# Graph attention: ScalarE's copy of the head sums moved ahead of the exp, and its copy of the maximum row moved one tile earlier

## What was changed

In ScalarE's instruction stream, the copy of the previous head's sums now stands ahead of the first exp of a head, where it stood behind it. The copies of part 1 of the maximum row now stand behind the exp of tile 1 of a head, where they stood behind the exp of tile 2. TensorE's and VectorE's streams are the same as before.

```diff
                     for i in range(m):
                         if not (last and i + 3 >= m):
                             z(it, i + 3)
+                        if H > 1 and i % NG == 0 and not (isinstance(it, int) and it == 0 and i == 0):
+                            sums_copy(2 * it + i // NG - 1)
                         e(it, i)
                         first = isinstance(it, int) and it == 0
-                        if H > 1 and i % NG == 0 and not (first and i == 0):
-                            sums_copy(2 * it + i // NG - 1)
                         if i % NG == 4 and not last:
                             head_rows(n, it + 1, i // NG, 0)
-                        if H > 1 and i == 2 and not first:
+                        if H > 1 and i == 1 and not first:
                             head_rows(n, it, 1, 1)
-                        if i == NG + 2 and not last:
+                        if i == NG + 1 and not last:
                             head_rows(n, it + 1, 0, 1)
```

## The computation

```python
e = leaky_relu(al_s[src] + al_d[dst], 0.2)
m = segment_max(e, dst, num_segments=n)
w = exp(e - m[dst])
z = segment_sum(w, dst, num_segments=n)
out = segment_sum(h[src] * (w / z[dst])[:, :, None], dst, num_segments=n)
```

## The kernel as it stood

| | before |
|---|---|
| median of 3 runs | 2237.83 us (2237.53 to 2242.81) |
| profiled execution, its own time | 2237.83 us |
| span of its profile | 2236.1 us |
| TensorE matmul busy | 1972.1 us (88%) |
| VectorE busy | 1223.9 us (55%) |
| ScalarE busy | 832.5 us (37%) |
| mean granted TensorE clock | 0.945 |

### Profiler output for the unedited kernel

The page is one execution under the profiler, slowest core; times in us unless marked ns, Lnnn a source line. Parts: engine busy times, 40 slices in busy tenths (PEclk is TensorE's granted clock), DMA queues, the critical chain, the costliest instruction groups (busy, mean ns, idle before and its releaser), DMA issues.

```text
span 2236.1 us, 34648 instructions
## 1 busy us (share of the span) xinstructions
PE 1972.1 (88%) x11182; PEld 1711.6 (77%) x11183; DVE 1223.9 (55%) x2242; ACT 832.5 (37%) x1117; POOL 552.5 (25%) x538
## 2 busy tenths in 40 slices
PE   6988888989999989689999999986778769768798
PEld 6888886759999967479999999984447557656676
DVE  7841224454443655555556555543553488665796
ACT  2221222322222223225555555542322237531576
POOL 0004746630000066343443332103650000000000
PEclk9999999999999999889999999997999979889799
DMA  4555657744555487548787787866861012100111
GB/s 155 156 160 157 178 154 265 265 141 138 170 174 187 149 265 245 175 159 279 260 271 269 270 274 269 274 218 207 269 208 36 1 49 54 57 28 6 60 59 59
DMA packets 204058, 378.40 MB, mean 169 GB/s; under 512 B 18971, under 2 KB 174412, under 8 KB 203962
## 3 DMA queue, kind: packets, MB, share of 16 engines
q1 hardware_dynamic: 171306, 246.23, 34.1%
q0 software_dynamic: 31216, 128.89, 18.1%
q10 hardware_dynamic: 1440, 1.97, 0.2%
HBM read 288.68 MB, written 88.34 MB: 169 GB/s over the span
## 4 chain that ended last, share of the span: by engine, by line
PE 36%; DVE 8%; DMA 5%; issue 4%; ACT 3%; another core or an unknown queue 1%; POOL 1%; ACTq 0%; SPq 0%; DVEq 0%; POOLq 0%
PE ps L1766 20%; PE ps L1972 4%; PE ps L1937 3%; DMA arena<-in_L_gnn_W_rel 2%; PE ps L1795 2%; PE ps L1900 2%; PE ps L2008 1%; PE ps L1648 1%; DMA arena<-U,ix 1%; PE ps L1643 1%; DVE arena L1379 1%; POOL arena L513 1%; PE ps L1568 1%; DVE arena L1413 1%
## 5 line engine op out<-in xcount | busy, mean ns | idle before, releaser
L1766 PE MATMUL ps<-w_hi,hT_hi 128*128 128x384 f32 x2052 | 723.0, 352 | 45.9 <-issue 13.6
L1766 PE MATMUL ps<-w_hi,hT_lo 128*128 128x384 f32 x2052 | 696.9, 340 | 0.7 <-issue 0.7
L1766 PE MATMUL ps<-w_lo,hT_hi 128*128 128x384 f32 x2052 | 696.4, 339 | 0.4 <-issue 0.4
L1766 PEld LDWEIGHTS ps<-w_hi,hT_hi 128*128 128x128 f32 x2052 | 393.7, 192 | 56.9 <-issue 22.9
L1766 PEld LDWEIGHTS ps<-w_lo,hT_hi 128*128 128x128 f32 x2052 | 393.9, 192 | 1.2 <-issue 1.0
L1766 PEld LDWEIGHTS ps<-w_hi,hT_lo 128*128 128x128 f32 x2052 | 392.4, 191 | 0.9 <-issue 0.9
L513 POOL DMA_INDIRECT arena<-U,ix x252 | 271.9, 1079 | 481.6 <-DMA U<-arena 359.1
L599 ACT ACTIVATE arena<-ps 128x384 f32<-128x384 f32 x160 | 78.2, 491 | 457.1 <-PE ps L1766 404.1
L1648 PE MATMUL ps<-arena,onehot 128*128 128x512 f32 x504 | 197.2, 516 | 16.2 <-DMA arena<-U,ix 7.0
L923 DVE TENSOR_TENSOR w_lo<-arena,w_hi 128x2304 fp32r<-128x2304 f32 x45 | 114.9, 2555 | 128.3 <-ACT w_hi L592 109.3
L1648 PEld LDWEIGHTS ps<-arena,onehot 128*128 128x128 f32 x504 | 90.5, 197 | 95.2 <-issue 90.8
(11 more groups left out here) (260 smaller groups left out, 2968.9 us busy)
## 6 DMA issues: line engine op xcount, KB each, us to landing
arena<-in_L_gnn_W_rel SPq DMA_DIRECT2D x74, 1152.0 KB, 6.0
U<-arena SPq DMA_DIRECT2D x292, 192.0 KB
arena<-in_L_gnn_W SPq DMA_DIRECT2D x36, 1152.0 KB
U<-z SPq DMA_DIRECT2D x28, 864.0 KB
arena<-rows_d SPq DMA_DIRECT2D x42, 320.0 KB, 3.4
arena<-in_L_gnn_root SPq DMA_DIRECT2D x4, 1152.0 KB
arena<-U,ix POOLq DMA_INDIRECT x252
arena<-in_L_gnn_W_root SPq DMA_DIRECT2D x2, 1152.0 KB
```

The lines of the kernel that those rows point to most:

```text
L1766: ins = pe.matmul(acc, l, r[:, j, kt, :], start=(n == 0), stop=(n == 3 * KT - 1))
```

## Measured

| | before | after |
|---|---|---|
| median | 2238.74 us (2237.53 to 2242.81) | 2267.19 us (2256.78 to 2273.80) |
| profiled execution, its own time | 2237.83 us | 2265.1 us |
| span of its profile | 2236.1 us | 2263.3 us |
| TensorE matmul busy | 1972.1 us | 1970.9 us |
| mean granted TensorE clock | 0.945 | 0.947 |

A forecast was written before the change was run, and what follows sets the result against it. The prediction took TensorE to bound the 12- and 8-head attention stages. Delays of 11 us at head starts and 16 us at tile 2 made 27 us, less 3 us for existing gaps: 24 us slower, thus 2262 us, range 2249 to 2272.

The forecast's parts named there:

- TensorE is the limit there, and ScalarE has idle time: 12- and 8-head attention stages: in 20 us of the 12-head stage TensorE is busy 19.71 us, ScalarE 16.60.
- An exp issued behind a wait comes late by what is queued there: Attention stages: ScalarE's exps now stand behind two waits for TensorE; one late for TensorE costs its full delay.
- Head starts: At a head's start the first exp follows the sums' copy: about 0.6 us late at 18 places, 11 us.
- Tile 2: Relu and exp stand behind the maximum row's copy, so the product starts 1.0 us late at 16 places: 16 us.
- 3 us taken off: Deduction from the predicted 27 us, as gaps TensorE already has may absorb a part of the delays.
- The other side: ScalarE's logit waits and TensorE's late-copy gaps pace heads; earlier copies save 0.2 us at 18 starts: 2234 us; faster 0.04.
- The sum of 24 us: Predicted total loss in both attention stages: 27 us of delays less 3 us, giving 2262 us.

## Looking back

### Why the prediction was right, and where its sizes were off

The main cause: in the two multi-head attention stages TensorE is the limit, and the change puts exps that TensorE needs next behind copies for which ScalarE must first wait for TensorE. TensorE then stands idle 0.72 or 0.73 us at each of 18 head starts and 0.91 to 1.03 us at tile 2 of 16 heads. From the first to the last copy of the sums in each, the two stages took 192.0 us before. With the copy of the sums moved alone they took 12.7 us more, with the copy of the maximum row moved alone 18.3 us more, and with both 32.1 us more.

Point by point:

- **TensorE is the limit there, and ScalarE has idle time.** Right. TensorE was busy 19.71 of 20 us at a granted clock of 1.00, and with 14.4 us more work put on ScalarE in a wait the two stages still took 192.0 us. So it wasn't the amount of ScalarE's work that mattered, at this size of it, but what stands behind which wait.
- **An exp issued behind a wait comes late by what is queued there.** Right. ScalarE goes strictly in its program's order: in the kernel after, its relu at 2136.79 and exp at 2137.52 start only after the row's copy at 2136.53, though ScalarE had been idle for 2.42 us before it. The Trainium skill, page "PSUM — Partial Sum Buffer", section "Engine vs sequencer instructions", says the same of ScalarE's queue, that it is strictly first in, first out; the trace agrees. With the row's copy placed between the relu and the exp, so that one slot stood behind the wait instead of two, TensorE waited 0.28 us instead of 1.03.
- **Head starts: 0.6 us at 18 places, 11 us.** Too small. In the 8-head stage, with the copy of the sums moved alone, a start costs 5.4 / 7 = 0.77 us, a full slot of ScalarE (0.72) and a little more. The full slot is lost because the exp, which could have run while ScalarE waits for the last product, now starts only after the copy. In the 12-head stage a start costs 7.3 / 11 = 0.66 us, as TensorE already lost time at seven of these starts before. At 0.77 us each, 18 starts make 13.9 us.
- **Tile 2: 1.0 us at 16 places, 16 us.** Too small. From the product of tile 1 to that of tile 2 it was 2.06 us before (2135.39 to 2137.45) and 3.25 us with the row's copy moved alone, 1.19 more; in the 8-head stage a place costs 7.3 / 6 = 1.22 us, which makes 19.5 us at 16. The prediction let the product start two slots of 0.72 us behind the start of the relu. In the kernel after it starts 1.60 us behind it (2136.79 to 2138.39): the relu counts one slot of 0.73 us, but the exp, the last in the queue, counts the 0.87 us from its start to the product's. The relu itself starts 0.26 us behind the copy's start, where it was 0.18.
- **3 us taken off because gaps of TensorE might absorb a part.** Right in kind, too large. The kernel before lost some 1.3 us at seven head starts of the 12-head stage, where ScalarE came late to the copy of the sums: 2.17 to 2.41 us from product to product instead of 2.03. In the changed kernel that loss is swallowed by the longer one, 2.83 or 2.84 us everywhere.
- **The other side: a head is paced by ScalarE's waits for VectorE's logits and by TensorE's gaps behind a late copy, with 2234 us.** These waits and gaps were there, but they were small for TensorE. In the 12-head stage ScalarE's waits for the logits fell from 14.2 to 2.6 us in all, since it now waits at the copies instead (24.3 us in front of the ten early copies of the row, 9.3 before), and yet every head became longer.

The sum of 24 us was thus 8.1 us short of the 32.1 us in the stages: 2.9 us in the head starts (13.9 for 11), 3.5 us in tile 2 (19.5 for 16), and 1.7 us in the deduction (1.3 for 3). The medians differ by 28.5 us. The stages ahead of attention, with unchanged code, came out 4.9 us shorter in the profile after than in the one before, and differ from run to run by several us. The measured 2267.19 us lies inside the range of 2249 to 2272 us, but near its end: 32.1 us on top of the 2237.83 us of the kernel before would be 2269.9 us, and the median of all thirteen runs of the kernel after, 2272.6 us, is just outside it.

### What to carry to other kernels

On an engine that goes in program order, ask of every instruction that waits for the limiting engine what stands behind it: the limiting engine pays for the instructions queued behind the wait that it needs next, less what slack it had there, even where the waiting engine has plenty of idle time. At tile 2 one queued slot of 0.72 us cost 0.40 us a place in the stages (6.4 us at 16 places) and two cost 1.14 us (18.3 us): the second cost its full length. Put work that is already ready, above all what the limiting engine takes next, ahead of the wait, and the copy that waits behind it. An earlier place in the program doesn't make such a copy run earlier: the copy of the maximum row began 1.38 us behind the start of tile 1's product before and 1.39 us behind it after, since what it waits for hadn't moved.

### What the runs showed of the hardware that wasn't expected

Idle time before the first matmul understates what a late operand costs: with the row's copy moved alone the matmuls of tile 2 show 1.03 us of idle time, while the weight loads show 1.29 us, and the distance between the products grew by 1.19 us. In the kernel before, where TensorE didn't wait, the first weight load of tile 2's product began at 2137.31, 0.14 us ahead of its first matmul at 2137.45, while TensorE still worked on the terms of a logit; behind a wait both begin within 0.01 us of each other (2124.61 and 2124.62). In these records the ends of matmuls are modelled, so the split of the last 0.2 us is approximate; the distance between starts is not.
